# The context's low part made on GpSimd between its subtractions, the expert weights' high parts converted on ScalarE

## The chip, the cores and the metric

One core of one Trainium2 chip runs the whole kernel. The metric is the device time of one execution in microseconds (us), from the first to the last instruction with what the launch adds around it. Lower is better.

## The reference, cut to what matters

The kernel computes one transformer layer on 8 sequences of 512 tokens of width 128: a layer norm, attention with 16 heads of 64, a post norm and residual, then a second layer norm and a mixture of 64 experts (8 taken per token) with one shared expert.

```python
def _L0_attn_ref(x, Wq, bq, Wk, bk, Wv, bv, Wo, bo, gamma, beta):
    q = jnp.einsum('bsd,dhk->bshk', x, Wq) + bq
    k = jnp.einsum('bsd,dhk->bshk', x, Wk) + bk
    v = jnp.einsum('bsd,dhk->bshk', x, Wv) + bv
    scores = jnp.einsum('bqhk,bshk->bhqs', q, k) * scale
    attn = jax.nn.softmax(scores, axis=-1)
    ctx = jnp.einsum('bhqs,bshk->bqhk', attn, v)
    attn_out = jnp.einsum('bqhk,hkd->bqd', ctx, Wo) + bo
    y = x + attn_out
...
x = x + _L0_attn_ref(_layernorm(x, axis=-1), ...)
x = x + _L0_ffn_ref(_layernorm(x, axis=-1), ...)   # router, 64 experts, shared expert
```

## The kernel before

**Split precision.** A float32 matmul operand is kept as two 16-bit tiles, a high part (the value rounded) and a low part (the value minus its high part), and a product is three matmuls: high by high, high by low, low by high. So nearly every tile costs one conversion (the high part) and one subtraction (the low part) on some engine. Who makes them is what the change is about.

**The two stages.** Attention comes first and ends near 700 us; the experts follow. Attention goes over 64 head pairs (8 sequences of 8 pairs), in a software pipeline with one instruction stream per engine: `run(p, u, batch)` holds what an engine does in step p, in four slots s = 0 to 3. Pairs 12 to 27 run in a hardware loop of 8 pairs on GpSimd, ScalarE and VectorE, the others are written out. Every engine runs its own list strictly in order, and counters (semaphores) tell it when a tile from another engine is there.

**What a step does**, in the names that the prediction uses, with p the pair of the step:

- TensorE (PE) makes the maxima, the scores (eight products, `scores(0)` to `scores(7)`), the projections of pair p + 3, the value product, the output product of pair p - 3, and the context of pair p - 1 in four parts, `context(0)` to `context(3)`. Part `context(0)` stands in slot 0 after `scores(0)` and `project(0)` and ahead of `scores(1)`. It goes over four key tiles k = 0 to 3, and ahead of tile k it waits for the k-th pair of numerator subtractions (`lo_pool`).
- ScalarE (ACT) takes the eight exponentials (L749, `exp_done`), one for each score product. In slot 2, between exponentials 4 and 5, it converts the context of pair p - 2 to its high part `ctx_h` (L785, `ctx_hi`).
- GpSimd (POOL) makes the numerators' low parts: `lo(s)`, two subtractions of 128x512 in each slot (L583), each waiting for its exponential. After slot 3 comes `split_weights`: in an even step the high part of one expert tile (a copy of 128x384, L596), in an odd step its low part (L600).
- VectorE (DVE) does the row maxima, the other low parts, the normalising of the context (`normalise`), and in slot 2 the context's low part `ctx_l` = context - `ctx_h` (L1143, `ctx_lo`).
- SyncE (SP) issues the transfers. `turn` waits for `ctx_lo` and transposes `ctx_h` and `ctx_l` for the output product, and the loads of the next expert weights wait for the low part of a former tile (`w_split`).

PE's context of pair p thus stands behind this row of work in step p: score product, exponential, `lo(3)` on POOL, and then `context(0)` of step p + 1.

The waits of `context` are these:

```python
for k in range(QT):
    if s == 0:
        if p == PAIRS:
            pe.wait_ge(lo_dve, 2 * k + 2)
        else:
            pe.wait_ge(lo_pool, 4 * (p - 1) + k + 1)
```

Of the kernel before, what the change touches and what calls it, by code (L numbers as in the profile page):

```python
# [22 lines left out]
ALU = mybir.AluOpType  # L23
# [5 lines left out]
HP = H // 2  # L29
PAIRS = B * HP  # L30
# [54 lines left out]
def layer(nc, x, Wq, bq, Wk, bk, Wv, bv, Wo, bo, gamma, beta, router_w, e_bias,  # L85
          Wg, Wu, Wd, SWg, SWu, SWd, out):
    with ExitStack() as ctx:  # L87
# [424 lines left out]
        def _(pool):  # L512
# [13 lines left out]
            def deviations(tiles, counted):  # L526
                pool.wait_ge(dve_step, counted)
                pool.tensor_tensor(stat[:, 1, tiles], stat[:, 6, tiles], half_pow_a[:, tiles], ALU.pow).then_inc(a_rstd, 1)
# [47 lines left out]
            def run(p, u, batch):  # L576
                def lo(s):

                    for h in range(2):
                        pool.wait_ge(exp_done, 8 * p + 2 * s + h + 1)  # L580
                        if s == 0 and h == 0:
                            wait(pool, ctx_ps, 2 * (p - 2) + 2)
                        last = pool.tensor_tensor(num_lo[:, u % 2, s, h, :], num[:, u % 2, s, h, :],  # L583
                                                  num_hi[:, u % 2, s, h, :, 1], ALU.subtract)
                    last.then_inc(lo_pool, 1)

                def split_weights():

                    v, vb = batch_of(u - u % 2, batch, 2)
                    tile, half = vb * (HP // 2) + v // 2, vb * (HP // 4) + v // 4  # L590
                    dst = slice(tile, tile + 1) if isinstance(tile, int) else bass.ds(tile, 1)
                    raw = w_raw[:, v // 2 % 2:v // 2 % 2 + 1, :, :]
                    if u % 2 == 0:
                        pool.wait_ge(w_in[v // 2 % 2], (half + 1) * 48)
                        pool.wait_ge(pool_const, 6)
                        pool.tensor_copy(w_hi[:, dst, :, :], raw).then_inc(w_hi_done, 1)  # L596
                    else:
                        pool.wait_ge(w_hi_done, tile + 1)
                        pool.wait_ge(pool_const, 6)
                        pool.tensor_tensor(w_lo[:, dst, :, :], raw, w_hi[:, dst, :, :],  # L600
                                           ALU.subtract).then_inc(w_split, 1)

                for s in range(4):
                    if isinstance(p, int) and (p, s) in DEVIATIONS_AT:
                        deviations(*DEVIATIONS_AT[p, s])
                    if valid(p) and not (isinstance(p, int) and p == PAIRS - 1):
                        lo(s)
                    if isinstance(p, int) and (p, s) == (ROUTE_0, 1):
                        constants()
                    for k in block_0_at(POOL_0, p, s):  # L610
                        route(0, 0, k)
                if not isinstance(p, int) or -2 <= p - u % 2 < PAIRS:
                    split_weights()
# [24 lines left out]
        def _(act):  # L638
# [88 lines left out]
            def run(p, u, batch, slots=range(4)):  # L727
                t = p + 3

                def hi(which, n):  # L730

                    act.wait_ge(qk_proj, 2 * t + which + 1)
                    if which == 0 and (not isinstance(t, int) or t >= 2):

                        act.wait_ge(max_scores, 4 * (t - 2) + 1)
                        act.wait_ge(stacked[(u + 1) % 2], 32 * ((p + 1) // 2 + 1) if isinstance(p, int)
                                    else batch * (HP // 2 * 32) + 32 * ((u + 1) // 2 + 1))
                    bias = (bq8, bk_c)[which]
                    nc.scalar.activation(flat[:, (u + 3) % 2, (ZQH, ZKH)[which], :], proj_bank(t, which), ACT.Identity,  # L739
                                         bias=bias[:, n:n + 1]).then_inc(qk_hi, 1)  # L740

                def exponential(j):

                    if not valid(p):
                        return
                    if j == 0:
                        wait(act, ctx_ps, 2 * (p - 2) + 2)
                    act.wait_ge(scores_t, 8 * p + j + 1)
                    nc.scalar.activation(num[:, u % 2, j // 2, j % 2, :], ps_st[ST_BANK[j]], ACT.Exp).then_inc(exp_done, 1)  # L749

                for s in slots:
                    if s == 0:
                        if isinstance(p, int) and p == 1:
                            act.wait_ge(dve_step, A_DONE)
                            act.wait_ge(vo_lo, 2)
                        exponential(0)
                        if valid(t):
                            hi(0, batch_of(u, batch, 3)[0])
                        exponential(1)
                    if s == 1:  # L760
                        exponential(2)
                        if valid(p, 1):
                            act.wait_ge(max_done, 4 * (p + 1) + 4)
                            wait(act, maxrow_ps, p)
                            if isinstance(p, int) and p < 1:
                                act.wait_ge(negmax_zero, 1)
                            nc.scalar.activation(negmax[:, 0:2 * QT].rearrange("p (h t) -> p t h", h=2),  # L767
                                                 rmax[:, (u + 1) % 2, :, :], ACT.Copy,
                                                 bias=EXP_SHIFT / ROW_SCALE, scale=-1.0 / ROW_SCALE).then_inc(negmax_done, 1)
                        exponential(3)  # L770
                        if valid(t):
                            hi(1, batch_of(u, batch, 3)[0])
                    if s == 2:
                        if valid(p, 1):
                            act.wait_ge(maxrow_ps, p + 1 + 1)
                            wait(act, max_stacked[u % 2], 32 * (p // 2 + 1) if isinstance(p, int)
                                 else batch * (HP // 2 * 32) + 32 * (u // 2 + 1))
                            nc.scalar.activation(negmax_rows[0:2 * QT, :], ps_turn[0:2 * QT, 0:P],
                                                 ACT.Copy).then_inc(maxrow, 1)
                        exponential(4)  # L780
                        if valid(p, -2):
                            act.wait_ge(ctx_done, 2 * (p - 2) + 2)
                            wait(act, turned[(u + 1) % 2], 32 * ((p - 3) // 2 + 1) if isinstance(p, int)
                                 else batch * (HP // 2 * 32) + 32 * ((u - 3) // 2 + 1))
                            nc.scalar.activation(ctx_h, ctxn[:, u % 2, :, :].rearrange("p t c -> p (t c)"),  # L785
                                                 ACT.Copy).then_inc(ctx_hi, 1)
                        exponential(5)
                    if s == 3:
                        exponential(6)
                        if valid(p):  # L790
                            act.wait_ge(v_proj, p + 1)
                            wait(act, ctx_ps, 2 * (p - 2) + 2)
                            nc.scalar.activation(v_hi[:, u % 2, :, :, 0:K],  # L793
                                                 ps_proj.rearrange("p (t h c) -> p t h c", t=QT, h=2),
                                                 ACT.Copy).then_inc(v_hi_done, 1)
                        exponential(7)
                    if isinstance(p, int) and p < FIRST:
                        rest_of_a(p, s)
                    for k in block_0_at(ACT_0, p, s):
                        route(0, 0, k)  # L800
# [40 lines left out]
        def _(dve):  # L841
# [234 lines left out]
            def run(p, u, batch, slots=range(4)):  # L1076
# [38 lines left out]
                for s in slots:  # L1115
# [18 lines left out]
                    if s == 2:  # L1134
                        if isinstance(p, int) and p == -2:
                            low(1)
                        row_max(p + 2, u + 2, 0)
                        if not isinstance(p, int) or p != -2:
                            low(1)
                        row_max(p + 2, u + 2, 1)  # L1140
                        if valid(p, -2):
                            dve.wait_ge(ctx_hi, p - 2 + 1)
                            nc.vector.tensor_tensor(ctx_l, ctxn[:, u % 2, :, :].rearrange("p t c -> p (t c)"),  # L1143
                                                    ctx_h, ALU.subtract).then_inc(ctx_lo, 1)
# [429 lines left out]
```

## Time and profile before

| | |
|---|---|
| time, median of 3 runs | 1245.67 us (1244.72 to 1246.34) |
| the profiled execution | 1246.53 us, of it 1244.7 us span |
| granted TensorE clock, mean over the span | 0.997 |
| PE busy | 1219.1 us (98%) |
| DVE busy | 1059.1 us (85%) |
| POOL busy | 994.2 us (80%) |
| ACT busy | 834.9 us (67%) |

The span runs from the first to the last instruction of the profiled execution; 1.8 us of its time lie around it. The profiled execution is 0.86 us above the median. Busy shares are means over both stages.

### The profile page before, as it was taken

To read this page: it belongs to the slowest core of one execution; us is meant where nothing else is said; L and a number is where in the kernel's file an instruction comes from. 1 tells how busy PE (TensorE), PEld (TensorE's weight loads), DVE (VectorE), ACT (ScalarE), POOL (GpSimd) and SP (SyncE) were. 2 spreads that over 40 slices of the span, in tenths; PEclk is the share of its full clock that TensorE was granted. 3 is DMA by queue.
4 is the path that set the end of the run, shared out by engine and by line. 5 is a ranking of instruction groups with operands and counts; after the bars stand their busy time and mean duration, and the time that the engine had idled before them with its cause. 6 is when DMAs were issued, how large, how long until landed. Compare 5 with 4: busy or idle time off the path is not lost. (4 is left out here: it accounts for less than half of the span.)

```text
span 1244.7 us, 33421 instructions
## 1 busy us (share of the span) xinstructions
PE 1219.1 (98%) x12331; PEld 674.8 (54%) x12331; DVE 1059.1 (85%) x1975; ACT 834.9 (67%) x1588; POOL 994.2 (80%) x1222
## 2 busy tenths in 40 slices
PE   6999999999999999999999999999999999999998
PEld 2465666666666666666666644444444444444443
DVE  5799888888888998989999788787878888787875
ACT  4577876666666667676666666666666676667554
POOL 3788888888888999989889586868687877777665
PEclk9999999999999999999999999999999999999999
DMA  8454565655656656465665343544444444444442
GB/s 173 118 110 111 98 113 110 115 111 116 110 116 106 125 108 116 107 112 110 117 109 117 78 146 117 153 135 141 138 147 136 141 135 141 136 136 134 136 142 87
DMA packets 189055, 152.73 MB, mean 123 GB/s; under 512 B 105760, under 2 KB 146528, under 8 KB 188896
## 3 DMA queue, kind: packets, MB, share of 16 engines
q1 hardware_dynamic: 188896, 150.63, 51.1%
q8 instruction: 97, 1.59, 0.6%
q14 instruction: 62, 0.51, 0.1%
HBM read 80.16 MB, written 3.15 MB: 67 GB/s over the span
## 5 line engine op out<-in xcount | busy, mean ns | idle before, releaser
L1218 PE MATMUL bank<-arena 128*128 128x65 f16 (+5 forms) x12202 | 1209.4, 264 | 19.1 <-DVE arena L1086 7.4
L1218 PEld LDWEIGHTS bank<-arena 128*128 128x128 f16 (+3 forms) x12202 | 660.3, 98 | 555.1 <-issue 89.1
L583 POOL TENSOR_TENSOR arena<-arena 128x512 f16<-128x512 f32 x504 | 537.7, 1092 | 83.7 <-ACT arena L749 83.4
L623 POOL TENSOR_TENSOR arena<-arena 128x256 f16<-128x256 f32 x528 | 341.8, 673 | 132.5 <-ACT arena L813 127.0
L749 ACT ACTIVATE arena<-bank 128x512 f32<-128x512 f32 x512 | 291.6, 594 | 174.9 <-PE bank L1218 172.3
L1086 DVE TENSOR_REDUCE arena<-bank 128x2 f32<-128x1024 f32 x256 | 311.6, 1219 | 38.1 <-PE bank L1218 37.6
L1183 DVE TENSOR_TENSOR arena<-arena,bank 128x512 f32<-128x512 f32 x264 | 181.8, 689 | 59.3 <-ACT bank L808 36.3
L813 ACT ACTIVATE arena<-arena 128x512 f16<-128x512 f32 x264 | 164.7, 624 | 96.8 <-DVE arena L1183 95.7
L1175 DVE TENSOR_TENSOR arena<-arena,bank 128x512 f32<-128x512 f32 x256 | 173.9, 679 | 26.3 <-PE bank L1218 23.8
L808 ACT ACTIVATE bank<-bank 128x512 f32<-128x512 f32 x264 | 153.3, 581 | 57.4 <-PE bank L1218 56.9
L1095 DVE SCALAR_TENSOR_TENSOR arena<-bank,arena 128x512 f16<-128x512 f32 x128 | 95.4, 745 | 22.8 <-ACT arena L739 22.5
L739 ACT ACTIVATE arena<-bank,arena 128x512 f16<-128x512 f32 x128 | 87.8, 686 | 16.2 <-PE bank L1218 14.1
L1143 DVE TENSOR_TENSOR arena<-arena 128x512 f16<-128x512 f32 x64 | 57.1, 892 | 3.7 <-ACT arena L785 3.7
L1111 DVE TENSOR_TENSOR arena<-bank,arena 128x256 f32<-128x256 f32 x128 | 54.3, 425 | 4.4
L1125 DVE TENSOR_TENSOR arena<-bank,arena 128x512 f32<-128x512 f32 (+1 forms) x64 | 43.6, 681 | 0.0
L1149 DVE TENSOR_TENSOR arena<-bank,arena 128x512 f16<-128x512 f32 x64 | 43.6, 681 | 0.0
L785 ACT ACTIVATE arena<-arena 128x512 f16<-128x512 f32 x64 | 39.8, 622 | 3.0 <-DMA arena<-arena 3.0
L793 ACT ACTIVATE arena<-bank 128x512 f16<-128x512 f32 x64 | 39.0, 610 | 0.5 <-PE bank L1218 0.4
L767 ACT ACTIVATE arena<-arena 128x8 f16<-128x8 f32 x64 | 13.3, 209 | 26.1 <-DVE arena L1086 25.8
L600 POOL TENSOR_TENSOR arena<-arena 128x384 f16<-128x384 f32 (+1 forms) x33 | 30.2, 915 | 0.2
L1109 DVE RECIPROCAL arena<-bank 128x4 f32<-128x4 f32 x128 | 22.7, 177 | 4.7 <-PE bank L1218 2.7
L707 ACT ACTIVATE arena<-arena 128x128 f32<-128x128 f32 x32 | 13.3, 482 | 16.8 <-POOL arena L556 16.8
(107 smaller groups left out, 375.8 us busy)
## 6 DMA issues: line engine op xcount, KB each, us to landing
arena<-coef_rows SPq DMA_DIRECT2D x512, 128.0 KB, 3.0
arena<-arena SPq DMA_DIRECT2D x256, 128.0 KB, 2.5
arena<-arena SPq DMA_DIRECT2D x64, 256.0 KB, 3.4
arena<-in_L_attn_x SPq DMA_DIRECT2D x9, 256.0 KB, 3.8
arena<-in_L_ffn_Wg SPq DMA_DIRECT2D x32, 64.0 KB, 2.6
arena<-in_L_ffn_Wu SPq DMA_DIRECT2D x32, 64.0 KB, 2.2
arena<-in_L_ffn_Wd SPq DMA_DIRECT2D x32, 64.0 KB, 2.1
arena<-arena SPq DMA_DIRECT2D x128, 1.0 KB
```

Of the source, the lines that this page charges most:

```text
L583: last = pool.tensor_tensor(num_lo[:, u % 2, s, h, :], num[:, u % 2, s, h, :], num_hi[:, u % 2, s, h, :, 1], ALU.subtract)
L623: last = pool.tensor_tensor(hid_lo[:, r, at], hid[:, r, at], hid_hi[:, r, at], ALU.subtract)
L739: nc.scalar.activation(flat[:, (u + 3) % 2, (ZQH, ZKH)[which], :], proj_bank(t, which), ACT.Identity, bias=bias[:, n:n + 1]).then_inc(qk_h ...
L749: nc.scalar.activation(num[:, u % 2, j // 2, j % 2, :], ps_st[ST_BANK[j]], ACT.Exp).then_inc(exp_done, 1)
L808: nc.scalar.activation(ps_gate[r % 3], ps_gate[r % 3], ACT.Silu).then_inc(silu_done, 1)
L813: nc.scalar.activation(hid_hi[:, r, :], hid[:, r, :], ACT.Copy).then_inc(hid_hi_done, 1)
L1086: nc.vector.tensor_reduce(rmax[:, up % 2, q, :], max_bank(pair, q).rearrange("p (h k) -> p h k", h=2), AX.X, ALU.max).then_inc(max_done, 1)
L1095: nc.vector.scalar_tensor_tensor(out=flat[:, (u + 3) % 2, (ZQL, ZKL)[which], :], in0=proj_bank(t, which), scalar=(bq8, bk_c)[which][:, n:n ...
L1143: nc.vector.tensor_tensor(ctx_l, ctxn[:, u % 2, :, :].rearrange("p t c -> p (t c)"), ctx_h, ALU.subtract).then_inc(ctx_lo, 1)
L1175: nc.vector.tensor_tensor(prod[:, i % 2, :], coef_b[:, j % 4, :], ps_up[i % 3], ALU.mult).then_inc(prod_done, 1)
L1183: nc.vector.tensor_tensor(hid[:, i % 6, :], prod[:, i % 2, :], ps_gate[i % 3], ALU.mult).then_inc(hid_done, 1)
L1218: return nc.tensor.matmul(out_, lhsT, rhs, start=start, stop=stop, skip_group_check=True)
```

## The change

Two pieces of work change their engine, and nothing is added or left out. The context's low part (`ctx_l`), a subtraction of 128x512 in each step from p = 2 on, goes from VectorE to GpSimd, where it stands in slot 2 ahead of `lo(2)`; only the steps after the last pair keep it on VectorE. The high part of an expert tile, a conversion of 128x384 in every second step, goes from GpSimd to ScalarE, where it stands at the end of slot 3, after exponential 7. The low part of the expert tile stays on GpSimd.

```diff
@@ gpsimd, split_weights @@
                     raw = w_raw[:, v // 2 % 2:v // 2 % 2 + 1, :, :]
-                    if u % 2 == 0:
-                        pool.wait_ge(w_in[v // 2 % 2], (half + 1) * 48)
-                        pool.wait_ge(pool_const, 6)
-                        pool.tensor_copy(w_hi[:, dst, :, :], raw).then_inc(w_hi_done, 1)
-                    else:
+                    if u % 2:
                         pool.wait_ge(w_hi_done, tile + 1)
...
                 for s in range(4):
                     if isinstance(p, int) and (p, s) in DEVIATIONS_AT:
                         deviations(*DEVIATIONS_AT[p, s])
+                    if s == 2 and valid(p, -2):
+                        pool.wait_ge(ctx_hi, p - 2 + 1)
+                        pool.tensor_tensor(ctx_l, ctxn[:, u % 2, :, :].rearrange("p t c -> p (t c)"),
+                                           ctx_h, ALU.subtract).then_inc(ctx_lo, 1)
                     if valid(p) and not (isinstance(p, int) and p == PAIRS - 1):
                         lo(s)
@@ scalar @@
+                def weights_hi():
+                    v, vb = batch_of(u, batch, 2)
+                    tile, half = vb * (HP // 2) + v // 2, vb * (HP // 4) + v // 4
+                    dst = slice(tile, tile + 1) if isinstance(tile, int) else bass.ds(tile, 1)
+                    act.wait_ge(w_in[v // 2 % 2], (half + 1) * 48)
+                    nc.scalar.activation(w_hi[:, dst, :, :], w_raw[:, v // 2 % 2:v // 2 % 2 + 1, :, :],
+                                         ACT.Copy).then_inc(w_hi_done, 1)
...
                         exponential(7)
+                    if s == 3 and u % 2 == 0 and (not isinstance(p, int) or -2 <= p < PAIRS):
+                        weights_hi()
@@ vector @@
-                        if valid(p, -2):
+                        if isinstance(p, int) and p >= PAIRS and valid(p, -2):
                             dve.wait_ge(ctx_hi, p - 2 + 1)
                             nc.vector.tensor_tensor(ctx_l, ...)
```

GpSimd's list before, in steps 4 and 5 (L583 are the numerators' subtractions, L596 the copy to the weights' high part, L600 their low part; x7 stands for seven rows alike, the words in brackets are the counters waited for):

```order
L583 TENSOR_TENSOR arena<-arena 128x512 [waits ctx_ps,exp_done]
L583 TENSOR_TENSOR arena<-arena 128x512 [waits exp_done] x7
L596 CAST arena<-arena 128x384 [waits pool_const,w_in1]
L583 TENSOR_TENSOR arena<-arena 128x512 [waits ctx_ps,exp_done]
L583 TENSOR_TENSOR arena<-arena 128x512 [waits exp_done] x7
L600 TENSOR_TENSOR arena<-arena 128x384 [waits pool_const,w_hi_done]
```

GpSimd's list in the same two steps of the changed kernel, where L604 is the context's low part and the weights' low part has become L596:

```order
L583 TENSOR_TENSOR arena<-arena 128x512 [waits ctx_ps,exp_done]
L583 TENSOR_TENSOR arena<-arena 128x512 [waits exp_done] x3
L604 TENSOR_TENSOR arena<-arena 128x512 [waits ctx_hi]
L583 TENSOR_TENSOR arena<-arena 128x512 [waits exp_done] x4
L583 TENSOR_TENSOR arena<-arena 128x512 [waits ctx_ps,exp_done]
L583 TENSOR_TENSOR arena<-arena 128x512 [waits exp_done] x3
L604 TENSOR_TENSOR arena<-arena 128x512 [waits ctx_hi]
L583 TENSOR_TENSOR arena<-arena 128x512 [waits exp_done] x4
L596 TENSOR_TENSOR arena<-arena 128x384 [waits pool_const,w_hi_done]
```

The row of eight subtractions is cut in the middle: four stand behind an instruction that waits for `ctx_hi`, and the copy of the even step is gone.

ScalarE's list before, at the end of step 4 and the start of step 5 (L749 are exponentials, L785 makes `ctx_h`, L793 the values' high part, L687 normalises tokens, L739 converts a projection):

```order
L785 ACTIVATE arena<-arena 128x512 [waits turned1,ctx_done]
L749 ACTIVATE arena<-bank 128x512 [waits scores_t] x2
L793 ACTIVATE arena<-bank 128x8x64 [waits ctx_ps,v_proj]
L749 ACTIVATE arena<-bank 128x512 [waits scores_t]
L687 ACTIVATE arena<-arena 128x128 [waits a_shift]
L687 ACTIVATE arena<-arena 128x128 x3
L749 ACTIVATE arena<-bank 128x512 [waits scores_t,ctx_ps]
```

And in the changed kernel, where L757 is the weights' high part (`ctx_h` is L794 now, the values' high part L802):

```order
L794 ACTIVATE arena<-arena 128x512 [waits turned1,ctx_done]
L749 ACTIVATE arena<-bank 128x512 [waits scores_t] x2
L802 ACTIVATE arena<-bank 128x8x64 [waits ctx_ps,v_proj]
L749 ACTIVATE arena<-bank 128x512 [waits scores_t]
L757 ACTIVATE arena<-arena 128x384 [waits w_in1]
L687 ACTIVATE arena<-arena 128x128 [waits a_shift]
L687 ACTIVATE arena<-arena 128x128 x3
L749 ACTIVATE arena<-bank 128x512 [waits scores_t,ctx_ps]
```

`ctx_h` keeps its place between exponentials 4 and 5; the conversion of the weights comes between exponential 7 and exponential 0 of the next step.

## Rows read from the trace of the kernel before

**Rows 1.** The page: busy us, share of the span and instructions of each engine.

```profile
PE 1219.1 (98%) x12331; PEld 674.8 (54%) x12331; DVE 1059.1 (85%) x1975; ACT 834.9 (67%) x1588; POOL 994.2 (80%) x1222
```

**Rows 2.** Stretches: length, busy us per engine, granted TensorE clock, DMA share, GB/s.

```profile
62.00:167.00 105.00, 103.17 (x1443) 65.38 (x1442) 97.11 (x156) 81.01 (x166) 90.75 (x86) 0.98 0.53 108
166.39:332.37 165.98, 165.98 (x2418) 104.97 (x2417) 147.58 (x209) 113.64 (x225) 146.53 (x145) 1.00 0.59 113
332.37:405.11 72.74, 72.74 (x1059) 45.59 (x1058) 64.15 (x92) 50.14 (x99) 64.29 (x64) 1.00 0.59 110
405.11:688.14 283.03, 281.21 (x4096) 176.34 (x4095) 260.95 (x437) 196.50 (x387) 255.75 (x260) 1.00 0.59 113
```

**Rows 3.** ACT in order of time, step 29: start, length, [idle before <-releaser].

```profile
344.50 1.08 ACT L749 ACTIVATE arena<-bank 128x512 f32<-128x512 f32 x2 [0.28 <-PE bank L1218]
...
348.61 0.60 ACT L749 ACTIVATE arena<-bank 128x512 f32<-128x512 f32 x1 [0.90 <-PE bank L1218]
349.10 0.62 ACT L785 ACTIVATE arena<-arena 128x512 f16<-128x512 f32 x1
...
351.34 0.60 ACT L749 ACTIVATE arena<-bank 128x512 f32<-128x512 f32 x1 [0.15 <-PE bank L1218]
353.15 0.60 ACT L749 ACTIVATE arena<-bank 128x512 f32<-128x512 f32 x1 [1.22 <-PE bank L1218]
...
354.89 1.08 ACT L749 ACTIVATE arena<-bank 128x512 f32<-128x512 f32 x2 [0.46 <-PE bank L1218]
```

**Rows 4.** POOL in order of time, step 29.

```profile
345.18 3.04 POOL L583 TENSOR_TENSOR arena<-arena 128x512 f16<-128x512 f32 x3 [0.36 <-ACT arena L749]
349.28 4.48 POOL L583 TENSOR_TENSOR arena<-arena 128x512 f16<-128x512 f32 x4 [1.07 <-ACT arena L749]
353.72 0.92 POOL L600 TENSOR_TENSOR arena<-arena 128x384 f16<-128x384 f32 x1
```

**Rows 5.** DVE in order of time, slot 2 of step 29.

```profile
350.07 0.80 DVE L1143 TENSOR_TENSOR arena<-arena 128x512 f16<-128x512 f32 x1
350.91 0.18 DVE L1109 RECIPROCAL arena<-bank 128x4 f32<-128x4 f32 x1
```

**Rows 6.** POOL in order of time, end of step 39 and start of step 40.

```profile
454.24 4.48 POOL L583 TENSOR_TENSOR arena<-arena 128x512 f16<-128x512 f32 x4
458.68 0.91 POOL L600 TENSOR_TENSOR arena<-arena 128x384 f16<-128x384 f32 x1
459.55 4.03 POOL L583 TENSOR_TENSOR arena<-arena 128x512 f16<-128x512 f32 x4
```

**Rows 7.** ACT in order of time, steps 40 and 41.

```profile
457.54 0.60 ACT L749 ACTIVATE arena<-bank 128x512 f32<-128x512 f32 x1 [1.22 <-PE bank L1218]
...
459.60 1.09 ACT L749 ACTIVATE arena<-bank 128x512 f32<-128x512 f32 x2 [0.78 <-PE bank L1218]
...
464.20 0.62 ACT L785 ACTIVATE arena<-arena 128x512 f16<-128x512 f32 x1
...
469.99 1.09 ACT L749 ACTIVATE arena<-bank 128x512 f32<-128x512 f32 x2 [0.47 <-PE bank L1218]
```

**Rows 8.** POOL's subtractions by line: duration ns min/median/max, first and last start.

```profile
L583 POOL TENSOR_TENSOR arena<-arena x504: 1028/1039/1560, 33.0 to 696.9; 128x512 f16<-128x512 f32 x168
L600 POOL TENSOR_TENSOR arena<-arena x33: 909/914/923, 24.2 to 698.9; 128x384 f16<-128x384 f32 x25, 128x384 f32 x8
L560 POOL TENSOR_TENSOR arena<-arena x8: 1266/1277/1279, 484.1 to 1118.6; 128x512 f32<-128x512 f32 x8
L537 POOL TENSOR_TENSOR arena<-arena x2: 2122/2123/2124, 19.4 to 21.5; 128x1024 f16<-128x1024 f32 x2
```

**Rows 9.** PE in order of time, in steps 2, 6 and 7.

```profile
61.57 2.62 PE L1218 MATMUL bank<-arena 128*128 128x512 f16 x25 [1.72 <-DVE arena L1086]
...
107.45 16.23 PE L1218 MATMUL bank<-arena 128*128 128x512 f16 x232 [1.35 <-DVE arena L1086]
124.05 0.79 PE L1218 MATMUL bank<-arena 128*128 128x65 f16 x8 [0.38 <-POOL arena L583]
```

**Rows 10.** Stretches as in rows 2, one after PE's 1.72 us wait, one around the 1.35 us wait.

```profile
62.70:66.10 3.40, 3.40 (x39) 2.38 (x38) 2.79 (x5) 1.40 (x4) 2.48 (x2) 0.50 0.60 148
105.00:115.00 10.00, 8.65 (x140) 5.81 (x137) 9.57 (x18) 5.82 (x11) 7.46 (x7) 1.00 0.49 108
```

## The prediction, as it was put on record

> **What bounds the kernel now.** I read the page first. PE is busy for 98% of the span and POOL for 80% [rows 1], but those are means over two stages, and the change touches attention alone. So next the table of stretches: from 166.39 to 405.11 us PE is busy without a gap (165.98 of 165.98, 72.74 of 72.74 us), from 405.11 to 688.14 it idles 1.82 of 283.03 us, and from 62 to 167 us 1.83 of 105 [rows 2]. In attention, then, TensorE's own work sets the pace, at its full granted clock. Taking work off VectorE can give back a part of some 3.7 us at most; adding lateness to something PE waits for can cost in every step.
>
> Then the order of time in one step, for the engines around the change. The ruler is exponential 1, which follows `context(0)` and `scores(1)` on PE: it starts at 344.50 in step 29 and at 354.89 in step 30, a period of 10.39 us [rows 3]. POOL runs close to that: three subtractions of the slots 0 and 1 end at 348.22, it idles 1.07 us until exponential 4 is there, and the four of the slots 2 and 3 run from 349.28 to 353.76 [rows 4]. So POOL has a hole of about one subtraction in each step. The question is whether `ctx_l` falls into that hole, and how late the last subtraction of a step may be.
>
> The second is answered by step 39, where POOL had extra work. There the last subtraction ends at 454.24 + 4.48 = 458.72 [rows 6] and exponential 1 of step 40 starts at 459.60, 0.88 us behind it and 2.06 us behind exponential 0 at 457.54 [rows 7]. In step 30 exponential 1 stands 1.74 us behind exponential 0 (354.89 - 353.15), and 1.13 us behind the end of the last subtraction at 353.76 [rows 3, 4]. So in step 40 POOL held PE for 2.06 - 1.74 = 0.32 us, and in an ordinary step the last subtraction has 1.13 - 0.88 = 0.25 us to spare. The delay isn't caught up: from there exponential 1 to exponential 1 takes 469.99 - 459.60 = 10.39 us again [rows 7], not less. What PE loses at this wait is lost for good.
>
> **The change, part by part.** *The context's low part on POOL.* It waits for `ctx_h`, which ACT makes after exponential 4: exponential 4 ends at 349.21 and `ctx_h` at 349.72 [rows 3]. POOL's hole is over at 349.28, before `ctx_h` is there. The new instruction can't use the hole; it lengthens it by 0.51 us and then runs ahead of four subtractions for which PE waits.
>
> Its length is not in the trace, so it is bounded. POOL's subtractions with a 16-bit operand of this kind take 0.914 us for 384 columns and 2.123 for 1024, 1.89 ns for a column, which makes 1.16 us for 512; the numerators' take 1.04 for 512 columns with another 16-bit format, a float32 one with two float32 operands 1.28 [rows 8]. Back to back they overlap by 0.04 us (four of 1.04 take 4.03 [rows 6, 8]). So `ctx_l` holds POOL for 1.12 us, between 1.00 and 1.24. I take 1.12, since `ctx_h` has the format of the weights' high part.
>
> *What VectorE no longer does.* Its `ctx_l` takes 0.80 us from 350.07 [rows 5], and while it runs one of the four subtractions is stretched: the four take 4.48 us there, and 4.03 where no such VectorE instruction is beside them (steps 29 and 40 [rows 4, 6]). With it gone POOL gets 0.45 back. VectorE's next instruction, the reciprocal at 350.91 [rows 5], may start earlier, but PE doesn't wait for it in a step without gaps.
>
> The loop through one step is then: exponential 1 to the end of `ctx_h`, 349.72 - 344.50 = 5.22 us, paced by PE (step 40: 464.82 - 459.60 = 5.22 too, though that step began late [rows 3, 7]); the hand-over to POOL, 0.07 (exponential 4 ends at 349.21, POOL starts at 349.28); `ctx_l` 1.12; four subtractions 4.03; and 0.88 from the last one to exponential 1. The sum is 11.32 us against 10.39: 0.93 more in a step. The other way round: 0.51 waiting for `ctx_h` + 1.12 work - 0.45 contention - 0.25 to spare = 0.93. With the bounds of `ctx_l` it is 0.81 to 1.05.
>
> The Trainium skill's GPSIMD Engine Reference (Engine selection) says that a two-input elementwise operation belongs on VectorE, GpSimd being about two times slower for it. By that factor on the 0.80 us of rows 5, an estimate, `ctx_l` would hold POOL for 1.6 us, and the sum below would come to about +80 us instead of +52. The rows above price it lower, and the sum goes by them.
>
> POOL now issues the subtraction in the steps 2 to 62 in front of four others, 61 steps. In steps 2 and 6 PE waits 1.72 and 1.35 us for a VectorE reduction anyway [rows 9], which leaves 59. 59 x 0.93 = 54.9 us. From this goes what PE idles today for other reasons and what a held PE no longer has to wait for: I take 2 of the 1.82 + 0.38 us [rows 2, 9], and 1 for VectorE's relief in the early steps, where its reductions hold PE. That makes +52 us.
>
> *The weights' high part* leaves POOL, 0.50 us at the end of every second step, where its hole of 1.07 us would have taken it anyway; the wait for `ctx_h` comes after that hole, so this gives nothing. On ACT it stands between exponential 7, which ends at 351.94, and exponential 0 at 353.15, with 1.22 us of idle time [rows 3]; ACT converts 512 columns in 0.62 us (`ctx_h` [rows 3]), so 384 fit. I cost it at nothing. Queued behind it is exponential 0, then the projection's conversion, for which VectorE waits; without that cover 32 steps would lose up to 0.62 us each, 20 us. The wait on the weights' transfer moves to ACT with it; the transfer is issued two steps earlier, so nothing waits. Its low part ends later on POOL by the same 0.93 us that everything shifts, and SP's next weight load with it.
>
> *The transposes.* SP waits for `ctx_lo`. On POOL it comes at 349.72 + 0.07 + 1.16 = 350.95 instead of 350.87 [rows 3, 5], 0.08 us later, and the output product that needs it stands a step behind. Nothing.
>
> Against the profiled execution (1246.5 us, 1244.7 of it span) the sum is 1298.5; that execution lies 0.9 above the median, so the time I predict is **1298 us**.
>
> **The rivals.**
>
> *The delay is absorbed (no change).* PE would have to make up 0.93 us within each step. For it: PE's ends are modelled, so a busy PE could hide slack. Against it: in step 40 a delay of 0.32 us stayed whole. Should half of it be regained, the time is 1246 + 26 = 1272; should all, 1246.
>
> *Faster.* The stretched subtraction is the cost that counts, and moving `ctx_l` removes it. The mechanism: the four subtractions end 0.45 us sooner, and VectorE's 0.8 us a step relieve PE where it waits on reductions. The gain is a part of the 3.7 us that PE idles, so 1243. It decides if `ctx_l` is through POOL by 349.28 + 0.45 + 0.25 = 349.98 on the clock of step 29; with `ctx_h` ready at 349.72 there is 0.26 us for an instruction of 1.12. The skill's page SBUF — State Buffer (Who interferes with whom) states that a VectorE instruction with two SBUF inputs and a GpSimd one that reads SBUF exclude each other; the trace agrees (4.48 against 4.03 us), and by that rule alone the change is a gain.
>
> *The clock falls too.* After the wait of 1.72 us the granted clock was 0.50 (1.2 GHz) from 62.70 to 66.10; around the wait of 1.35 us it stayed 1.00 with PE busy 8.65 of 10 us [rows 9, 10]. The new idle is 0.93 of 11.3 us, less than the last in size and in share. A stretch of 3.4 us at half the clock does 1.7 us of work; should one come in every third step, 20 times 1.7 us more: 1332.
>
> *ACT becomes late.* The weights' conversion delays exponential 0 where ACT has no gap, in the few early steps that also normalise tokens there; three steps x 0.5 us, inside the range.
>
> **How the numbers follow.** The chain through POOL as computed: 0.76, with its own range of 1290 to 1308 (59 x 0.81 - 4 and 59 x 1.05). Slower, but half regained: 0.08. Absorbed, within 0.2% (2.5 us, about what a measurement of this kernel can tell from no change): 0.06. Faster: 0.05. The clock as well: 0.05. So faster 0.05, same 0.06, slower 0.89. The range is widened for errors of a tenth of a us in the chain, 59 x 0.1 = 6 us, and reaches some way to the half regained case: 1280 to 1313, with about 2 in 10 left out.
>
> **What the changed profile would show.** Exponential 1 to exponential 1 should be 11.2 to 11.4 us in the steps of the hardware loop, and PE should show an idle of about 0.9 us in each, ended by POOL's subtraction (L583). POOL's hole should grow from 1.07 to 1.2 to 1.6 us, ended by `ctx_h` and not by an exponential; `ctx_l` should take 1.04 to 1.28 us, and the four subtractions behind it 4.03. ACT's conversion of 384 columns should take about 0.5 us, with nobody waiting for it. The experts' stage should be as long as before. I am wrong if the period stays below 10.6 us, if the idle is ended by something other than POOL, or if the granted clock drops within attention.

## The result, and the profile after

| | before | changed |
|---|---|---|
| median (4 runs each) | 1246.01 us (1244.72 to 1247.61) | 1300.59 us (1298.9 to 1301.54) |
| ratio, with 95% interval | | 1.0435 (1.0423 to 1.0448) |
| the profiled execution | 1246.53 us, span 1244.7 | 1298.9 us, span 1297.1 |
| granted TensorE clock, mean | 0.997 | 0.998 |

The change costs 54.6 us, 4.4%; 52 were predicted. The changed page's busy line stands first, then its costliest groups that answer to the change (busy us, mean ns of one | idle time of the engine just before them, and what ended most of it):

```profile
PE 1226.1 (95%) x12331; PEld 677.2 (52%) x12331; DVE 1018.0 (78%) x1913; ACT 849.5 (65%) x1621; POOL 1022.4 (79%) x1251
```

```profile
L1229 PE MATMUL bank<-arena 128*128 128x65 f16 (+5 forms) x12202 | 1215.8, 264 | 64.3 <-POOL arena L583 47.0
...
L583 POOL TENSOR_TENSOR arena<-arena 128x512 f16<-128x512 f32 x504 | 509.5, 1041 | 28.0 <-ACT arena L749 27.8
...
L604 POOL TENSOR_TENSOR arena<-arena 128x512 f16<-128x512 f32 x62 | 72.1, 1163 | 88.0 <-ACT arena L794 87.9
```

VectorE is relieved by 41 us against [rows 1], and nobody profits. POOL has 28 us more to do, which is still only 79% of the span. What counts is in the idle times: POOL waits 87.9 us for `ctx_h` (L794), and PE now waits 47.0 us for POOL's numerator subtractions.

The order of time shows how the one makes the other. These are the rows of ScalarE in steps 29 and 30 of the changed kernel (start, length, [idle before <-releaser]; L794 is `ctx_h`, L757 the weights' high part):

```profile
364.11 1.09 ACT L749 ACTIVATE arena<-bank 128x512 f32<-128x512 f32 x2 [1.42 <-PE bank L1229]
...
368.21 0.60 ACT L749 ACTIVATE arena<-bank 128x512 f32<-128x512 f32 x1 [0.90 <-PE bank L1229]
368.70 0.62 ACT L794 ACTIVATE arena<-arena 128x512 f16<-128x512 f32 x1
...
375.43 1.08 ACT L749 ACTIVATE arena<-bank 128x512 f32<-128x512 f32 x2 [1.03 <-PE bank L1229]
...
382.76 0.52 ACT L757 ACTIVATE arena<-arena 128x384 f16<-128x384 f32 x1
```

GpSimd in the same steps (L604 is the context's low part, L596 the weights' low part):

```profile
369.40 1.16 POOL L604 TENSOR_TENSOR arena<-arena 128x512 f16<-128x512 f32 x1 [1.59 <-ACT arena L794]
370.52 4.03 POOL L583 TENSOR_TENSOR arena<-arena 128x512 f16<-128x512 f32 x4
374.52 0.91 POOL L596 TENSOR_TENSOR arena<-arena 128x384 f16<-128x384 f32 x1
375.39 4.03 POOL L583 TENSOR_TENSOR arena<-arena 128x512 f16<-128x512 f32 x4
380.73 1.16 POOL L604 TENSOR_TENSOR arena<-arena 128x512 f16<-128x512 f32 x1 [1.31 <-ACT arena L794]
```

And TensorE:

```profile
363.28 4.89 PE L1229 MATMUL bank<-arena 128*128 128x65 f16 x70 [0.78 <-POOL arena L583]
...
374.61 10.56 PE L1229 MATMUL bank<-arena 128*128 128x65 f16 x151 [0.40 <-POOL arena L583]
```

Read them as one loop. Exponential 1 at 364.11; `ctx_h` ends at 369.32 (5.21 later); POOL takes it at 369.40 (0.08); its next instruction begins at 370.52 (1.12); four subtractions end at 374.55 (4.03); exponential 1 of the next step stands at 375.43 (0.88). That is 11.32 us where [rows 3] had 10.39. POOL has an idle of 1.3 to 1.6 us in front of L604 in each of the plain steps 12 to 35, and PE waits for it. In steps 39 and 45, where POOL has other work ahead of L604, it doesn't idle there at all, and the period is 11.38 us all the same: what counts is when the four subtractions can start, not how long POOL idles.

The stretches (as [rows 2]) and the waits of PE between 176 and 743 us (engine line <- what it waited for: us in total, times, longest):

```profile
31.98:35.40 3.42, 2.96 (x16) 0.94 (x14) 2.34 (x3) 2.44 (x6) 3.11 (x4) 1.00 0.62 143
60.00:64.00 4.00, 3.76 (x49) 2.17 (x48) 3.21 (x6) 2.85 (x6) 4.00 (x5) 1.00 0.50 123
...
176.00:370.00 194.00, 180.43 (x2584) 113.16 (x2582) 145.91 (x205) 127.30 (x251) 163.40 (x162) 1.00 0.52 103
445.00:683.00 238.00, 221.71 (x3174) 138.08 (x3173) 187.41 (x316) 158.75 (x314) 208.48 (x214) 1.00 0.52 103
748.30:751.70 3.40, 3.17 (x20) 1.92 (x21) 0.69 (x1) 1.25 (x3) 0.18 (x1) 0.50 0.02 5
```

```profile
PE bank L1229 <- POOL arena L583: 38.9, 50, 1.4
PE bank L1229 <- DVE arena L1097: 1.0, 2, 0.8
```

PE, which idled for 1.8 of 522 us between 166 and 688 us in [rows 2], is now busy for 93% of the two long stretches, at the full granted clock, and nearly all of its waits are for POOL.

Where the 52.4 us between the two spans come from can be told off by the starts of exponential 1 (us, from the two traces):

| | before | changed | difference | gained or lost since the line above |
|---|---|---|---|---|
| step 2 | 55.78 | 53.70 | -2.08 | |
| step 3 | 69.08 | 65.58 | -3.50 | -1.42 in 1 step |
| step 8 | 124.88 | 124.41 | -0.47 | +3.03 in 5 steps |
| step 36 | 417.24 | 443.44 | +26.20 | +26.67 in 28 steps, 0.95 each |
| step 60 | 669.08 | 716.38 | +47.30 | +21.10 in 24 steps, 0.88 each |
| step 63 | 698.81 | 749.93 | +51.12 | +3.82 in 3 steps |
| end of the span | 1244.69 | 1297.10 | +52.41 | +1.29 in the experts |

From step 3 to step 63 the change costs 54.6 us. What lies around it goes for the most part with TensorE's clock. In the trace of before the granted clock stood at 0.50 (1.2 GHz) from 62.70 to 66.10 [rows 10], and once more ahead of it:

```profile
31.98:35.40 3.42, 3.42 (x10) 1.21 (x8) 1.44 (x3) 1.97 (x4) 1.30 (x2) 0.50 0.62 151
```

In the changed trace it was 1.00 (2.4 GHz) in both places (the stretches 31.98 to 35.40 and 60 to 64) and stood at 0.50 later, from 748.3 to 751.7, in steps 62 and 63. It fell at the end of a wait of PE for POOL, the longest wait of PE in this trace:

```profile
748.53 1.36 PE L1229 MATMUL bank<-arena 128*128 128x65 f16 x8 [2.09 <-POOL arena L583]
```

A stretch of 3.4 us at half the clock does 1.7 us of work, so it costs at most 1.7 us. Executions of one kernel seem to differ in the number of such stretches. The profiled execution of the changed kernel has a mean clock of 0.998 and 1298.9 us, its other three runs 0.995 to 0.996 and 1300.6 to 1301.5. One such stretch takes 0.0013 off the mean, so that would be about two more of them, an estimate from the means alone.

### The profile page after: what moved, and what is told of

It is laid out like the page before. It is cut to its first block and busy times, and to the rows that moved or that the text cites. A ratio compares the mean times of both kernels' runs of the same rounds, so it can differ in the third digit from the quotient of the medians.

```text
span 1297.1 us, 33398 instructions
## 1 busy us (share of the span) xinstructions
PE 1226.1 (95%) x12331; PEld 677.2 (52%) x12331; DVE 1018.0 (78%) x1913; ACT 849.5 (65%) x1621; POOL 1022.4 (79%) x1251
## 5 line engine op out<-in xcount | busy, mean ns | idle before, releaser
L583 POOL TENSOR_TENSOR arena<-arena 128x512 f16<-128x512 f32 x504 | 509.5, 1041 | 28.0 <-ACT arena L749 27.8
L749 ACT ACTIVATE arena<-bank 128x512 f32<-128x512 f32 x512 | 292.1, 596 | 235.3 <-PE bank L1229 232.7
L604 POOL TENSOR_TENSOR arena<-arena 128x512 f16<-128x512 f32 x62 | 72.1, 1163 | 88.0 <-ACT arena L794 87.9
L739 ACT ACTIVATE arena<-bank,arena 128x512 f16<-128x512 f32 x128 | 87.8, 686 | 15.1 <-PE bank L1229 11.8
L794 ACT ACTIVATE arena<-arena 128x512 f16<-128x512 f32 x64 | 39.8, 622 | 5.3 <-DMA arena<-arena 5.3
L802 ACT ACTIVATE arena<-bank 128x512 f16<-128x512 f32 x64 | 39.1, 610 | 0.1
L596 POOL TENSOR_TENSOR arena<-arena 128x384 f16<-128x384 f32 (+1 forms) x33 | 30.9, 935 | 0.0
L787 ACT ACTIVATE arena<-bank 8x128 f16<-8x128 f32 x64 | 17.0, 265 | 0.8
```

Source lines behind the costliest of these rows:

```text
L604: pool.tensor_tensor(ctx_l, ctxn[:, u % 2, :, :].rearrange("p t c -> p (t c)"), ctx_h, ALU.subtract).then_inc(ctx_lo, 1)
```

## The experiments

**The theory** (the chain): the loop exponential 1, `ctx_h`, `ctx_l` on POOL, four subtractions, exponential 1 sets the period, so the price is the wait for `ctx_h` (0.51) plus the work (1.12) less contention and slack. **Rivals:** the conversions moved to ScalarE cost the time; the price is that of any foreign instruction or wait among POOL's subtractions, whatever its length; POOL is simply too full.

### One part alone

The weights' part alone (the context's low part stays on VectorE):

```diff
 gpsimd
-                    if s == 2 and valid(p, -2):
-                        pool.wait_ge(ctx_hi, p - 2 + 1)
-                        pool.tensor_tensor(ctx_l, ...).then_inc(ctx_lo, 1)
 vector
-                        if isinstance(p, int) and p >= PAIRS and valid(p, -2):
+                        if valid(p, -2):
```

> Only the weights' high parts move to ScalarE; the context's low part stays on VectorE. The chain theory (the loss comes from the subtraction that stands on GpSimd between ctx_h and the last four numerator subtractions): exponential 1 to exponential 1 stays 10.39 us, the time is that of before, 1244 to 1248 us. The rival that ScalarE becomes late: 32 conversions of 0.52 us put exponential 0 off, between 1250 and 1263 us.

Measured: 1245.29 us (1242.84 to 1246.88), ratio 0.9994 (0.9985 to 1.0003). The conversions on ScalarE cost nothing that can be measured, and POOL, relieved of them, gains nothing.

The context's part alone (the high parts of the weights stay on POOL):

```diff
 gpsimd, split_weights
-                    if u % 2:
+                    if u % 2 == 0:
+                        pool.wait_ge(w_in[v // 2 % 2], (half + 1) * 48)
+                        pool.wait_ge(pool_const, 6)
+                        pool.tensor_copy(w_hi[:, dst, :, :], raw).then_inc(w_hi_done, 1)
+                    else:
 scalar
-                    if s == 3 and u % 2 == 0 and (not isinstance(p, int) or -2 <= p < PAIRS):
-                        weights_hi()
```

> Only the context's low part moves to GpSimd; the weights' high parts stay there too. The chain theory: GpSimd has 1.2 to 1.6 us of idle time ahead of the new subtraction, so the 0.5 us copy in every second step hides in it; period 11.33 us, 1299 to 1302 us. The rival that the load of GpSimd as a whole sets the time: 0.5 us more in every second step, 1308 to 1317 us. The rival that ScalarE's new work is part of the loss: under 1296 us.

Measured: 1302.81 us (1301.01 to 1304.0), ratio 1.0452 (1.0436 to 1.0468), 0.8 above what was expected; its interval overlaps that of the whole change. The whole loss is the context's subtraction.

### The same work at other places in the step

Half of the columns (the low part of the other half is left out; it is set to zero once at the start, a line not shown here):

```diff
-                        pool.tensor_tensor(ctx_l, ctxn..., ctx_h, ALU.subtract)
+                        pool.tensor_tensor(ctx_l[:, 0:S // 2], ctxn...[:, 0:S // 2],
+                                           ctx_h[:, 0:S // 2], ALU.subtract)
```

> The changed kernel, but GpSimd subtracts only the first 256 of the context's 512 columns in each step; the low part of the other 256 is left out (zero, set once at the start). Chain theory: the loop through a step is 5.22 to the end of ctx_h + 0.07 + about 0.59 for the half subtraction + 4.03 + 0.88 = 10.79 us, 0.40 over the old period, times 59 steps: 1266 to 1273 us, and the period of exponential 1 in the plain steps is 10.7 to 10.9. Rival, a fixed price for any instruction of GpSimd that waits for ctx_h there (the wait and the hand-over, not the work): hardly shorter than the changed kernel, 1290 us or more. Rival, the work below some size is absorbed: 1250 us or less.

Measured: 1271.35 us (1270.73 to 1274.59), ratio 1.02 (1.0183 to 1.0217). GpSimd and ScalarE in a step of it (its lines are one further down):

```profile
360.67 0.67 POOL L605 TENSOR_TENSOR arena<-arena 128x256 f16<-128x256 f32 x1 [1.59 <-ACT arena L795]
361.30 4.04 POOL L584 TENSOR_TENSOR arena<-arena 128x512 f16<-128x512 f32 x4
```

```profile
355.37 1.09 ACT L750 ACTIVATE arena<-bank 128x512 f32<-128x512 f32 x2 [0.92 <-PE bank L1230]
...
366.22 1.09 ACT L750 ACTIVATE arena<-bank 128x512 f32<-128x512 f32 x2 [0.55 <-PE bank L1230]
```

The period is 10.85 us. L605 holds POOL for 0.63 us (361.30 - 360.67) instead of 1.12, and the period is shorter by 11.33 - 10.85 = 0.48: the work stands in the loop one for one. A fixed price for the wait is out.

One slot later, between the subtractions of slot 2 and those of slot 3:

```diff
-                    if s == 2 and valid(p, -2):
-                        pool.wait_ge(ctx_hi, p - 2 + 1)
-                        pool.tensor_tensor(ctx_l, ...)
                     if valid(p) and ...: lo(s)
+                    if s == 2 and valid(p, -2):
+                        pool.wait_ge(ctx_hi, p - 2 + 1)
+                        pool.tensor_tensor(ctx_l, ...)
```

> The changed kernel with the context's low part one slot later on GpSimd, between the numerator subtractions of slot 2 and those of slot 3. Chain theory: the wait for ctx_h (0.51 us) is now covered by two subtractions, the work is not; the loop is 4.71 to the end of exponential 4 + 0.07 + 2.0 + 1.12 + 2.0 + 0.88 = 10.8 us, 0.4 over the old period, so 1265 to 1274 us, with PE still held by the last numerator subtraction in each step and GpSimd's hole back at about 1.1 us, ended by exponential 4. Rival, it is the order (any foreign instruction ahead of the last numerators costs about 0.93): 1295 us or more. Rival, only the wait for ctx_h costs: 1250 us or less.

Measured: 1274.11 us (1273.32 to 1275.5), ratio 1.0225 (1.0208 to 1.0242), the period 10.81. GpSimd:

```profile
371.78 2.04 POOL L583 TENSOR_TENSOR arena<-arena 128x512 f16<-128x512 f32 x2 [0.79 <-ACT arena L749]
373.78 1.16 POOL L606 TENSOR_TENSOR arena<-arena 128x512 f16<-128x512 f32 x1
```

L606 starts with no idle before it; POOL's idle is ended by exponential 4 again. 11.33 - 10.81 = 0.52 is the wait for `ctx_h`, predicted as 0.51. Two of the terms are thus measured apart.

Behind the last numerator subtraction:

```diff
-                    if s == 2 and valid(p, -2):
-                        pool.wait_ge(ctx_hi, p - 2 + 1)
-                        pool.tensor_tensor(ctx_l, ...)
                     if valid(p) and ...: lo(s)
+                    if s == 3 and valid(p, -2):
+                        pool.wait_ge(ctx_hi, p - 2 + 1)
+                        pool.tensor_tensor(ctx_l, ...)
```

> The changed kernel with the low part behind the last numerator subtraction of the step instead of ahead of the last four. Same work on every engine. The chain theory: nothing that PE waits for at the context stands behind it; the step has 1 us of idle time on GpSimd left to hold it; period 10.39 to 10.5 us, 1242 to 1252 us. A second wait is possible: the transposes start 3.5 us later, and ctx_h of the next step waits for them; if that decides, ScalarE shows a wait for a DMA ahead of ctx_h and the time lies between 1252 and 1285 us. The rival that the load or the speed of GpSimd sets the time: within 10 us of 1300.

Measured: 1250.77 us (1250.08 to 1252.05), ratio 1.0039 (1.0025 to 1.0052). The period is 10.37 to 10.39 as before in the plain steps but two, with all the work still on POOL: its load as a whole is not what the change costs. 4.8 us are left over. In this trace step 6 is 14.67 us long (12.49 before) and step 42 11.17 (10.39); the kernel with the late order in the plain steps alone, below, shows that they don't come from those.

`ctx_h` earlier, so that the subtraction falls into POOL's hole:

```diff
 scalar, slot 2
+                        <ctx_h: wait, activation, then_inc(ctx_hi, 1)>
                         exponential(4)
-                        <ctx_h: wait, activation, then_inc(ctx_hi, 1)>
```

> The changed kernel with ctx_h made ahead of exponential 4 instead of behind it, so that GpSimd can subtract in its idle time before exponential 4. Same work on every engine. The chain theory: ctx_h ends about 3.8 us behind exponential 1, the low part is through GpSimd 5.0 us behind it, the last numerator subtraction ends at 9.1 us where 9.5 is allowed; period 10.39 us, PE idle in the steps gone, 1241 to 1248 us. The rival that GpSimd's load sets the time (8 subtractions, the low part, half a weights' subtraction, 9.6 us in a step) or that GpSimd is slower for this operation: no gain from the order, within 10 us of 1300.

Measured: 1258.45 us (1255.79 to 1259.11), ratio 1.009 (1.0074 to 1.0105). The mechanism came as expected, the time did not. GpSimd in a plain step:

```profile
362.70 3.04 POOL L583 TENSOR_TENSOR arena<-arena 128x512 f16<-128x512 f32 x3 [0.60 <-ACT arena L749]
365.83 1.16 POOL L604 TENSOR_TENSOR arena<-arena 128x512 f16<-128x512 f32 x1
366.94 4.03 POOL L583 TENSOR_TENSOR arena<-arena 128x512 f16<-128x512 f32 x4
371.35 1.04 POOL L583 TENSOR_TENSOR arena<-arena 128x512 f16<-128x512 f32 x1 [0.37 <-ACT arena L749]
```

L604 starts 0.09 us behind the subtractions of slot 1, and the four behind it end at 370.97, 8.95 us after exponential 1 (362.02); in [rows 3, 4] it was 9.26. Exponential 1 of the next step stands at 372.42, and the period is 10.37 to 10.40 us in the plain steps but one. But the kernel misses the expectation by more than 10 us, which lie elsewhere: steps 2 and 6 are 16.05 and 15.84 us long (13.30 and 12.49 before), and some late steps are longer too. The next five kernels settle that.

### What was left over

`ctx_h` early in the kernel before, nothing else (the same edit of ScalarE):

> The kernel before, ScalarE making ctx_h ahead of exponential 4 and nothing else moved. Chain theory: PE is the bound and GpSimd isn't touched, so 1244 to 1249 us, the period 10.39; exponential 4 may come up to 0.3 us later, which GpSimd's slack of 0.25 just about takes. Rival, the 12 us by which the changed kernel with an early ctx_h missed come from ScalarE's new order (exponential 4 late): 1252 to 1260 us here too. If not, they come from what GpSimd's work does to VectorE and to the routing steps.

Measured: 1244.87 us (1243.7 to 1247.9), ratio 0.9992 (0.9983 to 1.0002). ScalarE's order is not the cause.

Then the late order and the early order in some of the steps only, VectorE making `ctx_l` in the others. The first edit is against the kernel with the low part behind the last subtraction, the other three against the kernel with `ctx_h` early; VectorE's part is not shown:

```diff
 gpsimd, late order in the steps 12 to 35
-                    if s == 3 and valid(p, -2):
+                    if s == 3 and (not isinstance(p, int) or 12 <= p < 36):
 gpsimd, early order in the steps 12 to 35; 2 to 11; 36 to 62
-                    if s == 2 and valid(p, -2):
+                    if s == 2 and valid(p, -2) and (not isinstance(p, int) or 12 <= p < 36):
+                    if s == 2 and valid(p, -2) and (isinstance(p, int) and p < 12):
+                    if s == 2 and valid(p, -2) and (isinstance(p, int) and 36 <= p < PAIRS):
```

> The context's low part on GpSimd behind the last numerator subtraction, but only in the 24 plain steps 12 to 35; in the early steps and those with routing work VectorE makes it, as before. The weights' high parts on ScalarE in all steps. If the 4.8 us that the late order cost in all steps come from the early and routing steps alone: 1243 to 1247 us, no difference from the kernel before. Rival, the late order costs a little in every step (4.8 us over 61 steps): 1247.5 to 1249 us.

Measured: 1245.48 us (1244.06 to 1246.73), ratio 0.9997 (0.9987 to 1.0006).

> The changed kernel with ctx_h ahead of exponential 4, GpSimd making the context's low part in the 24 plain steps 12 to 35 alone, VectorE in the others. If the miss of that version in all steps (12.5 us over the kernel before) lies in the early and the routing steps: 1243 to 1248 us, no difference from the kernel before. Rival, GpSimd's subtraction in the hole costs something in every step that the period doesn't show: 24 of 61 steps, 1249 to 1252 us.

Measured: 1245.33 us (1243.71 to 1247.36), ratio 0.9998 (0.9988 to 1.0008).

> As the kernel with ctx_h early, but GpSimd makes the context's low part in the steps 2 to 11 alone. By that kernel's exponentials the early steps lose 6.8 us (step 2: 2.8, step 6: 3.3), since GpSimd's subtraction lies beside VectorE's small operations for which PE waits: 1250 to 1255 us. Rival, step 2 and 6 were long by chance (a stretch at half the clock that comes in some executions): 1244 to 1248 us.

Measured: 1253.09 us (1251.94 to 1253.45), ratio 1.0054 (1.0036 to 1.0071).

> As the kernel with ctx_h early, but GpSimd makes the context's low part in the steps 36 to 62 alone, where it also has routing pieces in six steps. By that kernel's exponentials these steps lose 4.0 us, and the experts behind them 1.5: 1248 to 1252 us. Rival, the early steps carry the whole miss: 1244 to 1247 us.

Measured: 1249.48 us (1248.38 to 1252.62), ratio 1.0033 (1.002 to 1.0046).

So in the 24 plain steps the subtraction costs GpSimd nothing that can be measured, early or late; the early order loses 7.4 us in the first steps and 3.8 in the last. With the 0 between them that makes 11.2 of the 12.5 us; the rest is within the intervals.

The first steps: VectorE in step 6 of the kernel with the early order in steps 2 to 11 (small operations for the variance of the first layer norm, for the last 16 blocks of tokens, 16 columns), then GpSimd, then TensorE, and a stretch of the clock behind it:

```profile
109.56 1.12 DVE L886 SCALAR_TENSOR_TENSOR arena<-arena 128x16 f32<-128x16 f32 x1
110.72 0.99 DVE L888 TENSOR_SCALAR arena<-arena 128x16 f32<-128x16 f32 x1
```

```profile
109.50 1.15 POOL L604 TENSOR_TENSOR arena<-arena 128x512 f16<-128x512 f32 x1 [0.50 <-ACT arena L793]
110.64 1.04 POOL L583 TENSOR_TENSOR arena<-arena 128x512 f16<-128x512 f32 x1
```

```profile
113.02 1.16 PE L1229 MATMUL bank<-arena 128*128 128x512 f16 x6 [3.10 <-DVE arena L1097]
```

```profile
114.60:117.90 3.30, 3.30 (x40) 2.74 (x38) 1.36 (x4) 1.68 (x4) 2.04 (x3) 0.50 0.72 179
```

The same two operations in the kernel before:

```profile
105.75 0.17 DVE L875 SCALAR_TENSOR_TENSOR arena<-arena 128x16 f32<-128x16 f32 x1
105.96 0.17 DVE L877 TENSOR_SCALAR arena<-arena 128x16 f32<-128x16 f32 x1
```

L886 ends at 110.68, 0.03 us behind GpSimd's L604 (110.65), L888 at 111.71, 0.03 behind the next one (111.68). The two cost 2.11 us instead of 0.34, and PE's wait for the row maximum behind them grows from 1.35 [rows 9] to 3.10; then the granted clock falls to 0.50 (1.2 GHz) for 3.4 us, where it was 1.00 [rows 10]. In the kernel before, POOL's hole lay at this place. The Trainium skill's page SBUF — State Buffer (Who interferes with whom) calls the pair of ports that VectorE and GpSimd share an exclusive lock, held for a whole instruction, while the loser waits; these ends agree with it.

Step 2 goes the same way, with operations of 12 columns: PE waits 3.45 us for the row maximum where it was 1.72 [rows 9], and the clock stands at 0.50 for 6.8 us where it was 3.4 [rows 10].

```profile
63.75 11.51 PE L1229 MATMUL bank<-arena 128*128 128x512 f16 x112 [3.45 <-DVE arena L1097]
```

```profile
63.40:70.20 6.80, 6.45 (x47) 3.58 (x48) 3.83 (x7) 2.80 (x5) 2.45 (x3) 0.50 0.57 128
```

The last steps: POOL has routing pieces in some of them, and there the hole is already used. GpSimd and ScalarE in step 39 of the kernel with the early order in steps 36 to 62:

```profile
453.89 1.16 POOL L604 TENSOR_TENSOR arena<-arena 128x512 f16<-128x512 f32 x1
455.02 4.02 POOL L583 TENSOR_TENSOR arena<-arena 128x512 f16<-128x512 f32 x4
```

```profile
459.92 0.60 ACT L749 ACTIVATE arena<-bank 128x512 f32<-128x512 f32 x1 [1.46 <-PE bank L1229]
```

The last subtraction ends at 459.04, and exponential 1 follows 0.88 us behind it, the figure of step 40 before [rows 6, 7]. Five such steps lose 0.54 to 0.67 us each, 2.96 together. Step 62 loses 1.06 more, with PE waiting 1.90 us for POOL's L583 at its end.

No version beat the kernel before by more than the measurement can tell: the four that came nearest lie at 0.9992 to 0.9998 of it, each interval reaching over 1. In all of them PE idles for only 1.6 to 1.9 of the 517 us from 166 to 683 us (1.4 in the kernel before), so there is next to nothing left to win in that stretch.

## Why the prediction held, and where its sizes were off

- *The loop through a step.* Predicted 11.32 us, measured 11.33 in each step of the hardware loop. All its terms came (in brackets what step 29 measured): 5.22 (5.21), 0.07 (0.08), 1.12 (1.12, the subtraction itself 1.16), 4.03 (4.03) and 0.88 (0.88). Half the columns and the later slot showed the work (0.48 of 0.49) and the wait (0.52 for 0.51) apart.
- *The length of `ctx_l` on POOL.* It was priced from POOL's subtractions with the same 16-bit format at 1.16 us and came at 1.152 to 1.174 (below). On VectorE it took 0.80 [rows 5], beside a subtraction on POOL, and 0.675 at the least of its 64 times in the kernel before, so the ratio is 1.45 to 1.72. The rule of two times in the Trainium skill's GPSIMD Engine Reference (Engine selection), put on the 0.80 us, would have given an estimate of 1.6 us; the measured 1.16 decides against that here.
- *The contention.* The four subtractions take 4.03 instead of 4.48 us, so the gain behind the rival "faster" is real; it is 0.45 in a price of 1.63, as its own condition said.
- *The weights on ScalarE.* Costed at nothing; alone 0.9994 (0.9985 to 1.0003). The conversions take 0.516 us in the median, and no engine is shown to wait for one. Both durations by line in the changed kernel (ns min/median/max, first and last start):

```profile
L604 POOL TENSOR_TENSOR arena<-arena x62: 1152/1162/1174, 59.0 to 756.5; 128x512 f16<-128x512 f32 x62
```

```profile
L757 ACT ACTIVATE arena<-arena x33: 512/516/525, 19.4 to 744.9; 128x384 f16<-128x384 f32 x25, 128x384 f32 x8
```

- *The step that was mis-sized: what goes off the 54.9 us.* I took 3 off, and the runs show less. In the two traces the 59 steps of that sum (3 to 62 without step 6) cost 54.5 us, only 0.4 below it; step 6 adds 0.12. Some of the relief came: the steps 3, 4, 5 and 7 cost 2.91 instead of 3.72, and the steps 36 to 59, some with routing pieces, 0.88 on average (21.10 instead of 22.32), since POOL held PE in some of them before. Against it stand the steps 8 to 35, at 0.95 instead of 0.93 (0.63 in all), and the steps 60 to 62, which cost 3.82 instead of 2.79. PE has less to do in those three (10.14, 10.03 and 9.55 us before), and the loop through POOL shortens less: 11.33, 10.67 and 11.55. In step 62 a subtraction on VectorE (L1170) stands beside POOL's four, which take 4.48 us again, and the clock is at half for the last 1.64 us, which makes up to 0.8 of the 3.82. So 1298 was 2.6 below the median; that it lies within 1 us of the profiled execution is luck: by its mean clock that execution seems to have had fewer stretches at half the clock than the other three.
- *PE's idle.* I said about 0.9 us a step, ended by POOL. The profile shows 0.78 on average (38.9 us in 50 waits); PE's ends are modelled, and its busy time grew by 7.0 us over [rows 1] though it does the same work. The start-to-start period is the sounder ruler.
- *The experts* were to be as long as before; from exponential 1 of step 63 on they are 1.29 us longer in this execution. The second half of the stretch at half the clock lies there, 1.8 us of it, which makes up to 0.9.
- *The rivals.* "Absorbed" is out: 0.95 in each plain step, none regained. "The clock falls too" is out as a price in many steps: 1.00 in both long stretches. But a drop of the clock within attention was named as a sign of being wrong, and it came once, in step 62, from 748.3 on, at the end of the wait of 2.09 us. The trace of the context's part alone has the same (2.09 us, then 0.50 from 751.8). It costs at most 1.7 us. "ACT late" is out with the weights' part alone.

My own expectation of the kernel with `ctx_h` early fell by more than 10 us: I had looked at the plain steps alone, and the loss came from the first and the last steps.

## What to carry to other kernels

An engine at 80% with a hole of the right size isn't free: ask when the input of the moved instruction is there, and who stands behind it in the engine's row. Here the hole was over 0.44 us before the input came (349.28 against 349.72 [rows 3, 4]), and four instructions that TensorE needs stood behind; the same instruction behind those four, in the 24 plain steps, cost nothing that could be measured (ratio 0.9997, 0.9987 to 1.0006). And price a step by the loop that returns to itself, then look apart at the steps that differ, the first and the last, because a place that is free in a plain step may be taken there.

## What the runs showed of the hardware that I had not expected

- Two VectorE operations of 16 columns, 0.17 us each with GpSimd idle, took 1.12 and 0.99 us while a GpSimd subtraction of 512 columns was under way, and each ended 0.03 us behind it. They stand one behind the other in a chain that PE waits for, so the whole 2.11 us instead of 0.34 counted.
- GpSimd's subtraction with a 16-bit operand of this kind takes 0.67 us for 256 columns and 1.16 for 512: 1.9 ns a column and about 0.18 us that doesn't depend on the size.
